# Layer-0 attention: row maxima of the 256- and 128-column chunks for four heads in one VectorE operation over four PSUM banks

## Chip, cores and metric

One Trainium2 chip, one core. Times are device microseconds (us) of one launch; a kernel's time is the median of its runs.

## The reference

Two transformer-like layers on an input of 16 sequences x 512 positions x 128 features. The change touches the attention of layer 0 alone (16 heads of 8 features, causal):

```python
q = einsum('bsd,hde->bhse', inputs, W_q) + b_q      # and k, v in the same way
scores = einsum('bhse,bhte->bhst', q, k) / sqrt(8)
scores = where(causal, scores, -inf)
attn = softmax(scores, axis=-1)
wv = einsum('bhst,bhte->bshe', attn, v).reshape(B, S, -1)
return wv @ W_o.T + b_o
```

Around it stand layer norms, a gated recurrence (layer 0's feed-forward part), layer 1's attention with relative positions, and a mixture of eight experts.

## The kernel before

The program is a sequence of stages; the one concerned is the attention of layer 0, from about 198 us to 700 us of the span. In it each engine runs a loop of its own, written out by hand, and semaphores tie the loops together. An engine's instructions run in their written order.

**Units.** The 16 heads of each of the 16 batches form 4 groups of 4 heads. A group is worked off in 6 units (`GU` = 6), so there are 64 groups and `NALL` = 384 units. `where(v)` gives for unit v its batch, its group, its kind c of chunk and its half hp of the group's heads (two heads, `ab` = 0 and 1, in each half). In a group the units stand as phases 0 to 5: phases 0 and 1 have c = 0 (the last 128 queries against all 512 keys), phases 2 and 3 have c = 2 (queries 128 to 255 against 256 keys), phases 4 and 5 have c = 1 (queries 256 to 383 against 384 keys, and the first 128 queries against 128 keys); even phases are half hp = 0, odd ones hp = 1.

**The loop of TensorE (PE), L597 to L607**, runs over u and issues in each turn:
- `scores(u)` (L543 to L567): the two heads' scores into two of the four PSUM banks of `psS`, banks 0 and 1 for even u, 2 and 3 for odd u; then the causal mask by two small matmuls (L561, L565). Their last one signals `s_done`. It waits until the maxima of unit u - 2, whose banks it overwrites, are taken (`max_done`, L549), and in phase 4 for `n_split`;
- in phase 2, the transposition of the maxima `NM` of the group before (L602) into a corner of `psS`, signal `nt_done`;
- `transposed_scores(u - 14)` (L569 to L581): keys against queries, now with the maximum as two more rows of the queries (`NP`, stored there by DMA), into one of three banks of `psST`, signal `st_done`. It waits for the first exponential of the unit before (`exp_done`, L575);
- in odd turns, `values(u - 18)` (L583 to L595): eight or sixteen fp32 matmuls of probabilities and values into `psO`, signal `pv_done`. In phase 1 it waits for `o_evac`.

**ScalarE (ACT), L611 to L619**: two exponentials for each unit, `psST` to `PR`. **GpSimd (POOL), L524 to L537**: the causal mask on the probabilities, and a normalisation for each group. **SyncE (SP), L486 to L497**: stores `NP` into the query rows, and loads the next batches' stacks.

**The loop of VectorE (DVE), L623 to L654**, in each turn u:
- in phase 0, `L630` (transposition of `psO`) and `L632` (reciprocal) for an earlier group, after its `pv_done`;
- the maxima of unit u (L633 to L640): after `s_done`, one `tensor_reduce` for each chunk, over the unit's two banks, into `NM`. The kind c = 0 has a chunk of 512 columns, c = 2 one of 256, c = 1 one of 384 and one of 128; so a group takes eight reductions. The last one of a unit signals `max_done`;
- in phase 1, the two-step split of the group before's transposed maxima (L646, L648), after `nt_done`, signal `n_split`;
- once a batch, `L654`, the transposition of the normalised outputs.

Of the kernel before, what the change touches and what calls it, by code (L numbers as in the profile page):

```python
# [11 lines left out]
ALU = mybir.AluOpType  # L12
ACT = mybir.ActivationFunctionType
AX = mybir.AxisListType

P = 128
# [30 lines left out]
GU = 2 * len(CHUNKS)  # L47
# [56 lines left out]
def program(nc, a, out):  # L104
    with ExitStack() as ctx:
        def sem(name):
            return ctx.enter_context(nc.semaphore(name))

        def sb(where, name, shape, dt=F32):
            return where.enter_context(nc.sbuf_tensor(name, shape, dt))  # L110

        def ps(where, name, shape, dt=F32):
            return where.enter_context(nc.psum_tensor(name, shape, dt))
# [333 lines left out]
        NM = sb(pb, "NM", [P, 2, 2, 2, NST])  # L447
        NP = sb(pb, "NP", [HG * NST, 2, P], BF16)
        psS = ps(pb, "psS", [P, 4, S])
# [5 lines left out]
        s_done, max_done, nt_done, n_split = (sem(n) for n in ("s_done", "max_done", "nt_done", "n_split"))  # L455
# [4 lines left out]
        def where(v):  # L460

            return v // BU, v // GU % NG, ORDER[v % GU // 2], v % 2

        def keys_of(c):

            return ([(0, 0, 0, S)], [(1, P, 0, 3 * P), (3, 3 * P, 3 * P, S)], [(2, 2 * P, 0, 2 * P)])[c]
# [4 lines left out]
        def rows(ab, n):  # L471

            return slice(64 * ab, 64 * ab + n)

        with nc.Block() as block:
# [63 lines left out]
            @block.tensor  # L539
            def _(pe):  # L540
                pe.wait_ge(em_ready, 1)

                def scores(u):  # L543
                    n, g, c, hp = where(u)
                    s = n % 2
                    if u % (BU // 2) == 0:
                        pe.wait_ge(qk_in[s][u % BU // (BU // 2)], 192 * (n // 2 + 1))
                    if u >= 2:
                        pe.wait_ge(max_done, u - 1)  # L549
                    if u % GU == 4 and u >= GU:  # L550
                        pe.wait_ge(n_split, u // GU * 2)
                    for qb, c0 in CHUNKS[c]:
                        c1 = c0 + (qb + 1) * P
                        for ab in range(2):
                            r = rows(ab, NROW)
                            nc.tensor.matmul(psS[:, 2 * (u % 2) + ab, c0:c1],  # L556
                                             QS[r, s, 2 * g + hp, qb * P:(qb + 1) * P],
                                             KS[r, s, 2 * g + hp, 0:(qb + 1) * P], start=True, stop=False)
                        for ab in range(2):
                            r = rows(ab, 64)  # L560
                            nc.tensor.matmul(psS[:, 2 * (u % 2) + ab, c1 - P:c1], EM[r, 0, :], EM[r, 2, :],  # L561
                                             start=False, stop=False)
                        for ab in range(2):
                            r = rows(ab, 64)
                            ins = nc.tensor.matmul(psS[:, 2 * (u % 2) + ab, c1 - 64:c1], EM[r, 1, :], EM[r, 3, 64:P],  # L565
                                                   start=False, stop=True)
                    ins.then_inc(s_done, 1)  # L567

                def transposed_scores(v):  # L569
                    n, g, c, hp = where(v)  # L570
                    s = n % 2
                    if v % GU == 0:
                        pe.wait_ge(max_in[g], 64 * (n + 1))
                    if v:
                        pe.wait_ge(exp_done, 2 * v - 1)  # L575
                    for kb, q0, c0, c1 in keys_of(c):
                        for ab in range(2):
                            r = rows(ab, NROW + 2)
                            ins = nc.tensor.matmul(psST[:, (2 * v + ab) % 3, c0:c1], KS[r, s, 2 * g + hp, kb * P:(kb + 1) * P],  # L579
                                                   QS[r, s, 2 * g + hp, q0:S], start=True, stop=True)  # L580
                    ins.then_inc(st_done, 1)  # L581

                def values(v):  # L583
                    n, g, c, _ = where(v)
                    if v % BU == 1:
                        pe.wait_ge(v_ready, n + 1)
                    if c == 0 and v > GU:
                        pe.wait_ge(o_evac, v // GU)
                    pe.wait_ge(masked, v + 1)
                    for kb, q0, c0, c1 in keys_of(c):  # L590
                        for h in range(HG):
                            ins = nc.tensor.matmul(psO[GW * h:GW * (h + 1), q0:S], VG[:, n % 2, kb, HG * g + h, :],  # L592
                                                   PR[:, (v - 1 + h // 2) % PRING, h % 2, c0:c1],
                                                   start=(c == 0), stop=(kb == 3))
                    ins.then_inc(pv_done, 1)  # L595

                for u in range(NALL + LAG_V):  # L597
                    if u < NALL:
                        scores(u)
                    if u >= GU and u % GU == 2:  # L600
                        pe.wait_ge(max_done, min(u - 1, NALL))
                        nc.tensor.transpose(psN, NM[:, (u // GU - 1) % 2].rearrange("p a h q -> p (a h q)"), ident[:, :])\  # L602
                          .then_inc(nt_done, 1)
                    if LAG_S <= u < NALL + LAG_S:
                        transposed_scores(u - LAG_S)
                    if u >= LAG_V and (u - LAG_V) % 2 == 1:
                        values(u - LAG_V)  # L607
# [13 lines left out]
            @block.vector  # L621
            def _(dve):
                for u in range(NALL + LAG_NORM + 1):  # L623
                    v = u - LAG_O
                    if v >= 0 and v % GU == GU - 1 and v < NALL:
                        j = v // GU
                        dve.wait_ge(pv_done, 3 * (j + 1))
                        if j >= 2:
                            dve.wait_ge(scaled, j - 1)
                        nc.vector.transpose(OB[:, j % 2].rearrange("p q r -> p (q r)"), psO[:, :]).then_inc(o_evac, 1)  # L630
                        dve.wait_ge(o_evac, j + 1)
                        nc.vector.reciprocal(RI[:, j % 2].unsqueeze(2), OB[:, j % 2, :, HD:HD + 1]).then_inc(inverted, 1)  # L632
                    if u < NALL:  # L633
                        _, _, c, hp = where(u)
                        dve.wait_ge(s_done, u + 1)
                        for qb, c0 in CHUNKS[c]:
                            ins = nc.vector.tensor_reduce(NM[:, u // GU % 2, :, hp, qb],  # L637
                                                          psS[:, 2 * (u % 2):2 * (u % 2) + 2, c0:c0 + (qb + 1) * P],
                                                          AX.X, ALU.max, negate=True)
                        ins.then_inc(max_done, 1)  # L640
                    if u >= GU and u % GU == 1 and u // GU <= NGB:
                        j = u // GU - 1
                        dve.wait_ge(nt_done, j + 1)
                        if j:
                            dve.wait_ge(max_in[(j - 1) % NG], 64 * ((j - 1) // NG + 1))
                        nc.vector.tensor_scalar(NP[:, 0, :], psN, GAIN, None, ALU.add).then_inc(n_split, 1)  # L646
                        dve.wait_ge(n_split, 2 * j + 1)
                        nc.vector.scalar_tensor_tensor(NP[:, 1, :], psN, GAIN, NP[:, 0, :],  # L648
                                                       ALU.add, ALU.subtract).then_inc(n_split, 1)
                    v = u - LAG_NORM  # L650
                    if v >= 0 and v % BU == BU - 1:
                        n = v // BU
                        dve.wait_ge(scaled, NG * (n + 1))
                        nc.vector.transpose(OT_all[:, n, :], ON[:, n % 2].rearrange("p q g e -> p (q g e)")).then_inc(turned, 1)  # L654
# [738 lines left out]
```

## Time and profile before

| | |
|---|---|
| median of 3 runs | 1661.2 us (1660.86 to 1665.41) |
| profiled execution, its own time | 1661.97 us |
| its span | 1660.2 us |
| busy share of the span: PE, DVE, ACT, POOL | 76%, 72%, 39%, 41% |
| mean granted TensorE clock over the span | 0.883 of full speed |
| reductions of L637 | 385.9 us in 512 instructions |

The shares are over all stages; the attention of layer 0 is about 500 of the 1660 us. Engines are PE (TensorE's matmuls), PEld (its weight loads, which overlap them), DVE, ACT, POOL and SP. An arrow "A<-B" in an instruction is what it writes and what it reads (all tiles carved from one buffer appear as BIG); an arrow ahead of an engine in a wait is what ended it. Ends of matmuls are modelled, so a matmul's duration is longer than the time for which it holds the engine.

### The profile page before, as it was taken

To read this page: it belongs to the slowest core of one execution; us is meant where nothing else is said; L and a number is where in the kernel's file an instruction comes from. 1 tells how busy PE (TensorE), PEld (TensorE's weight loads), DVE (VectorE), ACT (ScalarE), POOL (GpSimd) and SP (SyncE) were. 2 spreads that over 40 slices of the span, in tenths; PEclk is the share of its full clock that TensorE was granted. 3 is DMA by queue.
4 is the path that set the end of the run, shared out by engine and by line. 5 is a ranking of instruction groups with operands and counts; after the bars stand their busy time and mean duration, and the time that the engine had idled before them with its cause. 6 is when DMAs were issued, how large, how long until landed. Compare 5 with 4: busy or idle time off the path is not lost. (4 is left out here: it accounts for less than half of the span.)

```text
span 1660.2 us, 27939 instructions
## 1 busy us (share of the span) xinstructions
PE 1254.7 (76%) x9697; PEld 578.3 (35%) x9698; DVE 1199.6 (72%) x1918; ACT 641.7 (39%) x1378; POOL 678.6 (41%) x875
## 2 busy tenths in 40 slices
PE   5959789899988999858846744689699948888700
PEld 3525333333333333335511100123233326666500
DVE  5737589999999999757759999889877714444311
ACT  4626357777777777724421021001000013444300
POOL 4636434444444444433217700168466510000076
PEclk9979879999999999978867567789799979999955
DMA  3444322121122112000001100000000031111133
GB/s 86 112 126 112 111 102 56 45 61 57 46 57 56 46 59 58 5 7 1 1 11 51 48 1 0 0 0 0 0 1 0 0 117 45 47 44 47 34 98 103
DMA packets 78910, 76.92 MB, mean 46 GB/s; under 512 B 15692, under 2 KB 70348, under 8 KB 78668
## 3 DMA queue, kind: packets, MB, share of 16 engines
q1 hardware_dynamic: 74699, 67.01, 14.1%
q0 software_dynamic: 4096, 8.40, 1.7%
q8 instruction: 71, 1.16, 0.3%
q14 instruction: 44, 0.35, 0.1%
HBM read 44.43 MB, written 30.41 MB: 45 GB/s over the span
## 5 line engine op out<-in xcount | busy, mean ns | idle before, releaser
L618 ACT ACTIVATE BIG<-psST 128x512 f32<-128x512 f32 (+1 forms) x768 | 361.8, 523 | 158.4 <-PE psST L579 145.8
L637 DVE TENSOR_REDUCE NM<-psS 128x2 f32<-128x1024 f32 (+3 forms) x512 | 385.9, 804 | 25.8 <-PE psS L565 25.8
L529 POOL TENSOR_SCALAR_AFFINE_SELECT BIG<-BIG 128x256 f32<-128x256 f32 x512 | 201.9, 406 | 277.3 <-ACT BIG L618 277.0
L882 POOL TENSOR_TENSOR BIG<-BIG 128x2048 f32<-128x2048 f32 x32 | 172.4, 5387 | 206.5 <-DVE BIG L1040 206.5
L1040 DVE SCALAR_TENSOR_TENSOR BIG<-BIG,relv,psA 128x1024 f32<-128x1024 f32 (+1 forms) x144 | 160.3, 1159 | 49.3 <-PE psA L1101 47.9
L592 PE MATMUL psO<-BIG 128*32 128x512 f32 (+3 forms) x2048 | 178.5, 443 | 0.3 <-POOL BIG L529 0.2
L556 PE MATMUL psS<-BIG 48*128 48x512 bf16 (+3 forms) x1024 | 151.2, 310 | 34.4 <-DVE NM L637 21.2
L1310 POOL DMA_INDIRECT HX<-sorted_y,pos x64 | 60.5, 946 | 261.0 <-DMA sorted_y<-BIG 241.8
L579 PE MATMUL psST<-BIG 50*128 50x512 bf16 (+3 forms) x1024 | 136.1, 303 | 32.7 <-ACT BIG L618 8.4
L1111 PE MATMUL psY<-BIG,WC 128*128 128x512 f32 x256 | 134.1, 651 | 4.6 <-ACT BIG L917 3.2
L1220 DVE SCALAR_TENSOR_TENSOR BIG<-BIG,psGU 128x352 f32<-128x352 f32 x72 | 37.5, 521 | 133.2 <-ACT BIG L1251 133.2
L1282 PE MATMUL psGU<-BIG 128*128 x288 | 106.2, 492 | 22.0 <-issue 18.9
L556 PEld LDWEIGHTS psS<-BIG 48*128 48x128 bf16 x1024 | 49.9, 94 | 164.0 <-DVE NM L637 141.9
L561 PE MATMUL psS<-BIG 64*128 64x128 bf16 x1024 | 106.0, 222 | 0.0
L1085 PE MATMUL psA<-BIG,uo_h 128*32 128x512 f32 x256 | 53.0, 915 | 60.1 <-DVE BIG L975 60.1
L565 PE MATMUL psS<-BIG 64*128 64x64 bf16 x1024 | 93.9, 191 | 0.0
L1085 PE MATMUL psA<-PQ,uo_h 128*32 128x256 f32 x512 | 60.9, 561 | 33.7 <-DVE PQ L975 30.0
L877 POOL DMA_INDIRECT sorted_x<-HX,pos x64 | 68.4, 1069 | 42.9 <-DVE eb L959 23.7
L975 DVE SCALAR_TENSOR_TENSOR PQ<-BIG,relk 128x1024 f32<-128x1024 f32 (+3 forms) x88 | 82.1, 1001 | 0.3
L917 ACT ACTIVATE BIG<-psY,bout 128x2048 f32<-128x2048 f32 x4 | 7.9, 1967 | 189.7 <-PE psY L1111 189.7
L1111 PEld LDWEIGHTS psY<-BIG,WC 128*128 128x128 f32 x256 | 46.3, 200 | 90.4 <-issue 82.2
L1101 PE MATMUL psA<-OT_all,spread 32*128 32x512 f32 x256 | 60.9, 734 | 22.1 <-DVE BIG L1040 18.9
(159 smaller groups left out, 2059.1 us busy)
## 6 DMA issues: line engine op xcount, KB each, us to landing
q_stack<-BIG SPq DMA_DIRECT2D x32, 192.0 KB, 2.7
k_stack<-BIG SPq DMA_DIRECT2D x32, 192.0 KB, 3.0
BIG<-q_stack SPq DMA_DIRECT2D x64, 96.0 KB
BIG<-k_stack SPq DMA_DIRECT2D x64, 96.0 KB
sorted_x<-BIG SPq DMA_DIRECT2D x8, 576.0 KB, 5.5
BIG<-sorted_x SPq DMA_DIRECT2D x72, 64.0 KB, 1.8
sorted_y<-BIG SPq DMA_DIRECT2D x72, 64.0 KB, 1.6
X<-in_x SPq DMA_DIRECT2D x16, 256.0 KB, 3.5
```

The lines of the kernel that those rows point to most:

```text
L529: ins = nc.gpsimd.affine_select(block_of, block_of, [[0, 2], [1, P]], ALU.is_ge, 0.0, base=0, channel_multiplier=-1)
L556: nc.tensor.matmul(psS[:, 2 * (u % 2) + ab, c0:c1], QS[r, s, 2 * g + hp, qb * P:(qb + 1) * P], KS[r, s, 2 * g + hp, 0:(qb + 1) * P], start ...
L561: nc.tensor.matmul(psS[:, 2 * (u % 2) + ab, c1 - P:c1], EM[r, 0, :], EM[r, 2, :], start=False, stop=False)
L579: ins = nc.tensor.matmul(psST[:, (2 * v + ab) % 3, c0:c1], KS[r, s, 2 * g + hp, kb * P:(kb + 1) * P], QS[r, s, 2 * g + hp, q0:S], start=Tr ...
L592: ins = nc.tensor.matmul(psO[GW * h:GW * (h + 1), q0:S], VG[:, n % 2, kb, HG * g + h, :], PR[:, (v - 1 + h // 2) % PRING, h % 2, c0:c1], s ...
L618: nc.scalar.activation(PR[:, v % PRING, ab, 0:w], psST[:, (2 * v + ab) % 3, 0:w], ACT.Exp)\
L637: ins = nc.vector.tensor_reduce(NM[:, u // GU % 2, :, hp, qb], psS[:, 2 * (u % 2):2 * (u % 2) + 2, c0:c0 + (qb + 1) * P], AX.X, ALU.max, n ...
L882: nc.gpsimd.tensor_tensor(PV[:, k % 3, 0], PV[:, k % 3, 0], PV[:, k % 3, 1], ALU.add).then_inc(pv_added, 1)
L1040: ins = nc.vector.scalar_tensor_tensor(PV[:, k % 3, g, a0:a1, :], keys(VT1, k0 + 2 * (a0 - i0), a1 - a0), relv1[:, delta + MAXREL:delta + ...
L1085: ins = nc.tensor.matmul(psA1[32 * i:32 * i + 32, t % 4, s], heads1[:, r, :], (PQ0, PQ1)[half][:, r, i, :], start=(r == 0), stop=(r == 1))
L1111: ins = nc.tensor.matmul(psY1[:, i, :], wout[:, :], PV[:, k % 3, 0, i, :], start=(cc == 0), stop=(cc == HB - 1))
L1282: ins = nc.tensor.matmul(psGU[:, s, c, 0:FI], XBT[:, s, :], GUWf[:, bass.ds(e * (2 * FI) + c * FI, FI)], start=True, stop=True)
```

## The change

Phases 2 and 3 share one reduction, issued in phase 3 over the four banks; phases 4 and 5 keep their own reduction of 384 columns each and share one of 128 columns, issued at the end of phase 5. `max_done` is raised by 2 at once in phases 3 and 5. The scores of unit u, which overwrite the banks of unit u - 2, wait accordingly for both units of a pair where unit u - 2 is of kind 1 or 2.

```diff
@@ scores(u), TensorE
                     if u >= 2:
-                        pe.wait_ge(max_done, u - 1)
+                        pe.wait_ge(max_done, u - 1 if where(u - 2)[2] == 0 else (u - 2) // 2 * 2 + 2)
@@ maxima, VectorE
                         dve.wait_ge(s_done, u + 1)
+                        m = NM[:, u // GU % 2]
                         for qb, c0 in CHUNKS[c]:
-                            ins = nc.vector.tensor_reduce(NM[:, u // GU % 2, :, hp, qb],
-                                                          psS[:, 2 * (u % 2):2 * (u % 2) + 2, c0:c0 + (qb + 1) * P],
-                                                          AX.X, ALU.max, negate=True)
-                        ins.then_inc(max_done, 1)
+                            if qb >= 2:
+                                ins = nc.vector.tensor_reduce(m[:, :, hp, qb],
+                                                              psS[:, 2 * (u % 2):2 * (u % 2) + 2, c0:c0 + (qb + 1) * P],
+                                                              AX.X, ALU.max, negate=True)
+                            elif hp:
+                                four = psS[:, :, c0:c0 + (qb + 1) * P].rearrange("p (h a) s -> p h a s", h=2)
+                                ins = nc.vector.tensor_reduce(m[:, :, :, qb].rearrange("p a h -> p h a"), four,
+                                                              AX.X, ALU.max, negate=True)
+                        if c == 0:
+                            ins.then_inc(max_done, 1)
+                        elif hp:
+                            ins.then_inc(max_done, 2)
```

## Rows read from the trace of the kernel before

**Rows 1.** Busy time, granted clock and DMA by stretch: the stage, its start.
```profile
core 0: us, PE busy (x) PEld busy (x) DVE busy (x) ACT busy (x) POOL busy (x), PEclk, DMA share, GB/s
240.00:690.00 450.00, 406.30 (x5634) 170.76 (x5626) 426.91 (x711) 328.59 (x698) 212.22 (x538) 1.00 0.18 52
210.00:240.00 30.00, 23.37 (x275) 9.95 (x279) 23.15 (x39) 16.01 (x35) 8.38 (x22) 0.74 0.23 82
```

**Rows 2.** Groups by shape, 220 to 690 us: busy us, mean ns of one.
```profile
L637 DVE TENSOR_REDUCE NM<-psS 128x2 f32<-128x1024 f32 x121 | 138.5, 1186 | 0.0
...
L637 DVE TENSOR_REDUCE NM<-psS 128x2 f32<-128x512 f32 x120 | 76.1, 671 | 0.0
...
L637 DVE TENSOR_REDUCE NM<-psS 128x2 f32<-128x256 f32 x122 | 50.2, 412 | 0.0
...
L654 DVE STREAM_TRANSPOSE OT_all<-BIG 128x512 f32<-128x512 f32 x14 | 9.7, 690 | 0.0
```

**Rows 3.** Waits, 220 to 690 us: us in total, times, longest us.
```profile
PEld psS L556 <- DVE NM L637: 133.6, 236, 1.7
...
PEld psST L579 <- ACT BIG L618: 44.1, 166, 0.6
DVE NM L637 <- PE psS L565: 19.1, 47, 0.9
...
PEld psST L579 <- DMA BIG<-NP: 5.8, 9, 1.7
```

**Rows 4.** Timeline of DVE in one plain group: start us, duration us.
```profile
517.83 0.71 DVE L630 STREAM_TRANSPOSE BIG<-psO 128x512 f32<-128x512 f32 x1
...
518.74 2.29 DVE L637 TENSOR_REDUCE NM<-psS 128x2 f32<-128x1024 f32 x2
...
521.45 1.27 DVE L637 TENSOR_REDUCE NM<-psS 128x2 f32<-128x512 f32 x2
523.06 2.49 DVE L637 TENSOR_REDUCE NM<-psS 128x2 f32<-128x768 f32 x4 [0.34 <-PE psS L565]
525.46 0.71 DVE L630 STREAM_TRANSPOSE BIG<-psO 128x512 f32<-128x512 f32 x1
```

**Rows 5.** Timeline of PE in the same group.
```profile
517.20 0.39 PE L556 MATMUL psS<-BIG 48*128 48x512 bf16 x2
...
517.51 0.38 PE L579 MATMUL psST<-BIG 50*128 50x384 bf16 x4
...
518.59 0.39 PE L579 MATMUL psST<-BIG 50*128 50x384 bf16 x4
518.91 1.06 PE L592 MATMUL psO<-BIG 128*32 128x512 f32 x8
519.96 0.28 PE L556 MATMUL psS<-BIG 48*128 48x256 bf16 x2
...
520.47 0.39 PE L579 MATMUL psST<-BIG 50*128 50x512 bf16 x2
...
521.56 0.39 PE L579 MATMUL psST<-BIG 50*128 50x512 bf16 x2
521.88 0.64 PE L592 MATMUL psO<-BIG 128*32 128x256 f32 x8
522.45 0.34 PE L556 MATMUL psS<-BIG 48*128 48x384 bf16 x2
...
523.82 1.07 PE L592 MATMUL psO<-BIG 128*32 128x384 f32 x16
524.83 0.39 PE L556 MATMUL psS<-BIG 48*128 48x512 bf16 x2
```

**Rows 6.** Timeline of DVE: L630 of the first group and of the 61st.
```profile
231.06 0.71 DVE L630 STREAM_TRANSPOSE BIG<-psO 128x512 f32<-128x512 f32 x1
...
695.97 0.68 DVE L630 STREAM_TRANSPOSE BIG<-psO 128x512 f32<-128x512 f32 x1
```

**Rows 7.** Groups by shape, a reduction of a later stage with 64 outputs.
```profile
L925 DVE TENSOR_REDUCE OT_all<-LOG 128x64 f32<-128x512 f32 x1 | 0.7, 686 | 4.6 <-DMA OT_all<-in_iotab 4.6
```

## Prediction

> **What bounds the kernel now.** I read the stage's busy times first, then the groups of instructions by shape, then the waits, then one plain group engine by engine. The change lies in the layer-0 attention stage, where VectorE (DVE) is busy 426.9 of 450 us and TensorE (PE) 406.3 of 450, at a granted clock of 1.00 [rows 1]. That looks like a DVE bound, but the waits say otherwise: DVE still stands 19.1 us waiting for scores (psS) that PE hasn't made, PE stands 133.6 us waiting for maxima and 44.1 us for exponentials [rows 3].
>
> One group of four heads is six units; call its phases 0 to 5 (chunks of 512, 512, 256, 256, 384+128, 384+128 columns). S is a unit's scores on PE (L556), R its maximum on DVE (L637), T a transposed-scores step (L579, 14 units behind), V a values step (L592, 18 behind, in phases 1, 3, 5). A plain group lasts 7.63 us (L630 at 517.83 and 525.46 [rows 4]). What closes on itself in it is a loop over three engines:
> - R0 starts 518.74, S2 starts 519.96 once R0's banks are free: 1.22
> - S2 to the T after it (520.47): 0.51 [rows 5]
> - that T to the next (521.56), which waits for the first exponential of it: 1.09
> - T to V (521.88) 0.32; V to S4 (522.45) 0.57; S4 to R4 (523.06) 0.61
> - R4 to L630 (525.46), four reductions back to back: 2.40; L630 to the next R0 0.91 (517.83 to 518.74) [rows 4]
>
> Sum 7.63, the whole period. So DVE has a hole before R4 (0.34 us in the timeline), and what is saved in R2 and R3 isn't on the loop. Only R4 to R0 and R0 itself are DVE work on it.
>
> **What the change does, part by part.**
> (a) R2 and R3 become one operation after S3; the two 128-column maxima of units 4 and 5 become one at the end of unit 5. Two instructions fewer in each of 64 groups, the same elements. What one is worth: two 512-element reductions take 1.27 us together, one of 1024 elements 1186 ns on the mean, so a join of these two saves 0.08 [rows 4, 2]. Two 256-element ones are 412 ns each and one of 512 is 671: 0.15 by the durations, but a duration overlaps the next start (2 x 671 is 1.34, seen 1.27; four with 2048 elements in all take 2.49 where 2 x 1186 is 2.37), so less: four in 2.49 against two of the same elements in 2.29 makes 0.10 for each. I take 0.07 of 0.05 to 0.10. Both joins are 0.14 a group, 9 us in 64 groups if both lay on the bound. The first lies in DVE's hole: nothing. The second is on the loop: -0.07, 4 us. The output grows from 2 to 4 values; a reduction of 512 elements to 64 values took 686 ns [rows 7] against 671 for 2 values, so that is nothing, 15 ns at most. A four-bank read isn't in the trace; I bound it by nothing and by what the join saves (0.07).
> The Trainium skill (Perfetto Trace Analysis, Optimizing Scalar/DVE Operations) puts the overhead of an operation on PSUM at about 125 ns and says that grouping helps where the engine is saturated: by that page a join is worth nearly twice the 0.07, 16 us in all for 128 of them if DVE set the end (an estimate). The same section says that where the engine isn't saturated but causes bubbles on others, breaking up instructions lets work complete sooner, which is against this change.
> (b) S4 must wait for the joined R3. Now it starts at 522.45, right after V, when R2 is long done. Joined, R2+R3 can start only when S3 is there: S3 and L648 both end about 521.45 [rows 4, 5], so the start is hardly moved; it ends 1.21 later, 522.66 to 522.70, and S4 starts 0.06 after that, some 0.3 late in a schedule otherwise unmoved. Queued behind S4 on PE are T, S5, T and V; DVE waits for S4.
> (c) The next group's S0 must wait for the joined 128-column maximum, the last thing that DVE does in the group; now it waits only for unit 4 and starts at 524.83, 0.63 before L630 does. This is the costly wait. L630 and L632 (0.91) cover S0's own 0.5 for R0. They don't cover what stands behind S0 in PE's queue: T, S1, T, V, and only then S2, which R1's successor needs. In the trace PE is free of V just as R0 ends (V starts 518.91 and holds PE for 1.01, as the later V from 523.82 to S0 at 524.83: 519.92; R0 starts 518.74 and is about 1.17 long: 519.91; S2 starts 519.96 [rows 4, 5]): there is no slack. So S0 a microsecond late makes V and S2 late, then the transposed maxima (L602), T, the exponential, V, S4, R4.
> (d) The new loop runs from S0 to S0, by rows: S0 to T 0.31; T to T (through the exponential) 1.08; T to V 0.32; V to S2 1.01 (as V at 523.82 to S0 at 524.83, same columns); S2 to T 0.51; T to T 1.09; T to V 0.32; V to S4 0.57; S4 to R4 0.61 [rows 5, 4]; R4 to the end of the joined maximum 2.41 (2.40 less the saved 0.07, and 0.08 for its end, which comes after the point where a successor could start: 523.06 + 2.49 against 525.46); to S0 0.06. Sum **8.29**. Here R2+R3 ends at about the moment at which V lets S4 start, so (b) and (c) don't add up.
>
> **The sum.** L630 stands at 231.06 and, 60 groups on, at 695.97 [rows 6]: 464.9 us, 7.75 on the mean. The excess over 7.63 is L654 (690 ns [rows 2], every fourth group, of which the hole hides all but 0.19: 2.8 us in 15 groups) and late NP transfers (5.8 us of waits [rows 3], about 4.3 in the time). In the changed kernel the stretch from the end of R2+R3 to R4 is 0.67 or more, so it hides L654 whole; T of a group comes 1 us later after its NP store than now, so most of the late transfers are covered: I leave 0.5. So 60 x 8.29 = 497.4, plus 0.5, less 464.9: +33.0. The groups before 231.06, at a granted clock of 0.74 [rows 1] and in part held by transfers, lose the overlap of S with R as well: bounds 0 and +4 (four groups at up to 1 us); I take +1.5. The last units after 695.97 hold no R: nothing. The other stages only move. Sum +34.5 on the profiled execution's 1661.97: 1696.5. The median shown, 1661.2, is 0.8 lower: 1695.7. A measurement here can tell about 0.3% (5 us) from no change.
>
> **Rivals.**
> *Only the first wait bites* (0.14). If S0's lateness is absorbed before S2, the loop is R0 to R2+R3 2.71 (518.74 to 521.45), 1.21, 0.06, 0.61, 2.33, 0.91: 7.83. 60 x 7.83 = 469.8, with 2.5 of late transfers and 1.5 at the start, less 464.9: +8.9, 1670. Against it: V and S2 have no slack now.
> *The waits cost nothing* (0.05), the other side. This needs V to be done by R0's end although S0 starts 1 us later: then S0's wait hides behind L630 and L632, S4's behind V, and the old loop stands. Then only the second join counts, 60 x 0.07 = 4: 1657, within 0.3% or just faster. It decides at S2: it must start at R0's end (1.22 after R0's start). Against it speaks the same lack of slack; for it, that the old loop has DVE's 0.91 between the groups as a cover.
> *DVE is the bound after all* (0.02): both joins count, -9: 1652. The 19.1 us of waits for scores [rows 3] speak against. With the 125 ns of the Trainium skill's page on trace analysis, it would be 1645.
> *A four-bank reduction costs as much as the two it replaces* (0.06), so the edit doesn't do what it says: the loop is 0.07 longer, +4: 1700.
> *The clock falls* (0.06). Before each S0 PE now stands idle: S4 to S0 becomes 0.61 + 2.41 + 0.06 = 3.08 where its work takes 2.38 (522.45 to 524.83), so 0.7 us a group that it doesn't idle now. Of the loop's 8.29 us, 2.47 are DVE's and 2.17 waits for exponentials; the other 3.65 at most double at the lower level, 1.2 GHz. In a quarter of the groups that is 15 x 3.65 = 55 us: 1751. Against it: the clock stood at 1.00 through the whole stage, a PE wait of 1.7 us for a late transfer included [rows 1, 3]. The Trainium skill (TensorE: Matmul & The Clock Gate, HAM oscillation) tells of kernels whose clock goes back to the low level at every wait between bursts; the trace shows waits here that didn't do it.
>
> **Numbers.** The forecast has 0.66, and 0.01 is left for no change at all by something not seen. The range for 8 in 10 takes in the first rival, from 1668, and ends at 1712: from 1695.7 up 4 for the four-bank read, 3 for the start, 4 if late transfers stay as they are, and 5 for small errors of the eleven terms of the loop (0.08 a group). Faster 0.02 (DVE the bound), same 0.06 (the waits cost nothing, or no change), slower 0.92.
>
> **What would show it.** Right: plain groups of 8.2 to 8.3 us from L630 to L630; S0 starting 0.06 after the last reduction of a group; V of phase 1 ending about a microsecond after R0; S2 waiting for nothing on DVE; DVE's busy time down by 4 to 12 us with its waits for psS grown to 20 to 60 us; 384 reductions instead of 512, of 1024 elements from four banks at 1.16 to 1.21 us; the clock at 1.00. Wrong: a period of 7.8 to 7.9 with S2 still released by R0 (first rival), 7.6 (second), a joined reduction above 1.25, or a clock under 1.00.

## The result, and the profile after

The changed kernel takes 1704.5 us (median of 4 runs, 1702.6 to 1707.7), the kernel before 1661.05 (a fourth run added to the three above): a ratio of 1.0257, 95% interval 1.0234 to 1.028. The forecast was 1695.7, range 1668 to 1712. Its profiled execution took 1702.55 us with a span of 1700.7, against 1661.97 and 1660.2: 40.6 us more, and that is what the traces can explain. S, R, T and V with the number of the phase are those of the prediction: scores, maximum, transposed scores and values; in the changed kernel R is at L639, a joined one at L644.

Where the time went is read from one instruction, L630, which stands once in each group. These are its first and its 61st start, to be held against [rows 6] (timeline of DVE, changed kernel):

```profile
233.25 0.71 DVE L630 STREAM_TRANSPOSE BIG<-psO 128x512 f32<-128x512 f32 x1
...
736.01 0.71 DVE L630 STREAM_TRANSPOSE BIG<-psO 128x512 f32<-128x512 f32 x1
```

Sixty groups now take 502.8 us and took 464.9: +37.8. The start of the stage adds 2.2 (233.25 against 231.06). From the 61st L630 to the end of the span it is 964.7 us against 964.2. So all of the loss lies in this stage but these 0.5 us.

Busy times and granted clock of the stage, changed kernel, columns as in [rows 1]:

```profile
240.00:690.00 450.00, 360.41 (x5202) 161.97 (x5200) 399.41 (x553) 302.99 (x644) 196.05 (x497) 1.00 0.18 50
```

Every engine is less busy than before (PE 360 for 406, DVE 399 for 427), and the clock is 1.00 as it was. No engine became the bound; the work waits more. Which wait it is shows in one group. DVE first, a group without the batch's transposition (timeline of DVE, changed kernel):

```profile
543.00 0.68 DVE L644 TENSOR_REDUCE NM<-psS 128x4 f32<-128x512 f32 x1
543.60 0.71 DVE L630 STREAM_TRANSPOSE BIG<-psO 128x512 f32<-128x512 f32 x1
...
544.51 2.29 DVE L639 TENSOR_REDUCE NM<-psS 128x2 f32<-128x1024 f32 x2
547.07 0.28 DVE L655 TENSOR_SCALAR NP<-psS 16x128 bf16<-16x128 f32 x1 [0.27 <-PE psS L602]
...
547.69 1.23 DVE L644 TENSOR_REDUCE NM<-psS 128x4 f32<-128x1024 f32 x1
549.59 1.82 DVE L639 TENSOR_REDUCE NM<-psS 128x2 f32<-128x768 f32 x2 [0.67 <-PE psS L565]
551.33 0.68 DVE L644 TENSOR_REDUCE NM<-psS 128x4 f32<-128x512 f32 x1
551.93 0.70 DVE L630 STREAM_TRANSPOSE BIG<-psO 128x512 f32<-128x512 f32 x1
```

Then PE in the same group:

```profile
543.74 0.39 PE L556 MATMUL psS<-BIG 48*128 48x512 bf16 x2 [0.65 <-DVE NM L644]
...
544.06 0.38 PE L579 MATMUL psST<-BIG 50*128 50x384 bf16 x4
...
545.13 0.39 PE L579 MATMUL psST<-BIG 50*128 50x384 bf16 x4 [0.39 <-ACT BIG L618]
545.46 1.06 PE L592 MATMUL psO<-BIG 128*32 128x512 f32 x8
546.45 0.28 PE L556 MATMUL psS<-BIG 48*128 48x256 bf16 x2
...
546.96 0.39 PE L579 MATMUL psST<-BIG 50*128 50x512 bf16 x2
...
548.05 0.39 PE L579 MATMUL psST<-BIG 50*128 50x512 bf16 x2 [0.49 <-ACT BIG L618]
548.37 0.64 PE L592 MATMUL psO<-BIG 128*32 128x256 f32 x8
548.98 0.34 PE L556 MATMUL psS<-BIG 48*128 48x384 bf16 x2
...
552.16 0.39 PE L556 MATMUL psS<-BIG 48*128 48x512 bf16 x2 [0.74 <-DVE NM L644]
```

S0 (543.74) waits 0.65 us for the joined 128-column maximum, whose end is 543.68 (543.00 plus 0.68), and the next one 0.74. In the kernel before, S0 started 0.63 us ahead of L630; now it starts 0.14 behind. R0's end (544.51 plus 1.16, 545.67) releases nobody: PE is still in V, and S2 starts at 546.45 without a wait on DVE. On DVE the longer loop shows as a new hole of 0.27 us, before L655, and as a hole before R4 that has grown from 0.34 to 0.67. The group is 8.33 us long, from L630 to L630; the next one is 8.40 (551.93 to 560.33), and so they alternate, 8.33 and 8.41 by their medians.

The sums of the waits show the same from another side. First two rows of the kernel before, 220 to 690 us, that go with [rows 3], then the changed kernel, 240 to 690 us (us in total, times, longest us):

```profile
PE psS L556 <- DVE NM L637: 16.0, 72, 0.3
...
PE psST L579 <- ACT BIG L618: 3.7, 9, 0.5
```

```profile
PEld psST L579 <- ACT BIG L618: 74.8, 160, 0.6
PEld psS L556 <- DVE NM L644: 49.2, 80, 0.9
PE psST L579 <- ACT BIG L618: 47.1, 107, 0.5
PEld psS L556 <- DVE NM L639: 45.3, 54, 0.8
...
PE psS L556 <- DVE NM L644: 37.9, 56, 0.7
DVE NM L639 <- PE psS L565: 27.4, 41, 0.7
...
DVE NP L655 <- PE psS L602: 17.0, 54, 0.4
```

The stretches differ, 470 and 450 us, but what moved is clear. PE's waits for maxima in its weight loads have fallen from 133.6 to 94.5, while those of its matmuls have risen from 16.0 to 37.9; the waits for exponentials have risen from 44.1 to 74.8 and from 3.7 to 47.1. The loss isn't more waiting for maxima in total, but waiting at a place where T, its exponential and V stand behind it.

### The profile page after: what moved, and what is told of

Same layout as the page of the kernel before. It is cut to its first block and busy times, and to the rows that moved or that the text cites. A ratio compares the mean times of both kernels' runs of the same rounds, so it can differ in the third digit from the quotient of the medians.

```text
span 1700.7 us, 27875 instructions
## 1 busy us (share of the span) xinstructions
PE 1240.2 (73%) x9697; PEld 584.4 (34%) x9698; DVE 1204.1 (71%) x1790; ACT 641.8 (38%) x1378; POOL 680.6 (40%) x875
## 3 DMA queue, kind: packets, MB, share of 16 engines
q8 instruction: 71, 1.16, 0.3%
## 5 line engine op out<-in xcount | busy, mean ns | idle before, releaser
L639 DVE TENSOR_REDUCE NM<-psS 128x2 f32<-128x1024 f32 (+1 forms) x256 | 263.4, 1071 | 43.2 <-PE psS L565 42.4
L644 DVE TENSOR_REDUCE NM<-psS 128x4 f32<-128x1024 f32 (+1 forms) x128 | 122.1, 954 | 4.0 <-PE psS L565 1.4
```

The costliest lines, as they stand in the source:

```text
L639: ins = nc.vector.tensor_reduce(m[:, :, hp, qb], psS[:, 2 * (u % 2):2 * (u % 2) + 2, c0:c0 + (qb + 1) * P], AX.X, ALU.max, negate=True)
L644: ins = nc.vector.tensor_reduce(m[:, :, :, qb].rearrange("p a h -> p h a"), four, AX.X, ALU.max, negate=True)
```

## The experiments

The experiments' edits are shown against the changed kernel where nothing else is said. Totals of one kernel differ by several us from run to run (the kernel before lay between 1656 and 1673 us over the experiments). The stage is steadier: each experiment is therefore read by its group (L630 to L630, median of its place in the cycle of four) and by the time of 60 groups, and the total is given beside them. The times of groups come from one profiled execution of each kernel; a few groups in it can be longer than the rest (in e12 one takes 10.48 us, with a wait of 2.7 us for a late transfer, and is in its 453.2).

| kernel | plain group, us | 60 groups, us | median, us | ratio to before (95%) |
|---|---|---|---|---|
| before | 7.63 | 464.9 | 1661.05 | |
| the change | 8.33 / 8.41 | 502.8 | 1704.5 | 1.0257 (1.0234 to 1.028) |
| e1: 256 joined alone | 8.06 | 483.5 | 1682.2 | 1.0117 (1.0069 to 1.0166) |
| e2: 128 joined alone | 8.29 / 8.37 | 499.8 | 1701.7 | 1.0225 (1.018 to 1.027) |
| e3: 128 joined, issued first | 7.57 | 458.6 | 1659.4 | 0.9965 (0.9941 to 0.9989) |
| e4: change, one wait for scores | 8.29 / 8.38 | 500.9 | 1705.2 | 1.0233 (1.0187 to 1.0278) |
| e5: change, other order of waits | 8.32 | 500.0 | 1702.7 | 1.0235 (1.0205 to 1.0264) |
| e8: change, T ahead of S0 | 8.00 | 480.5 | 1680.8 | 1.0098 (1.0069 to 1.0128) |
| e10: e1, one wait for scores | 8.03 | 481.8 | 1681.3 | 1.0124 (1.0086 to 1.0161) |
| e11: e10, signal raised by 1 | 7.96 | 477.7 | 1681.1 | one run, no interval |
| e9: e3, V ahead in phase 3 | 7.41 | 450.4 | 1651.0 | 0.9923 (0.9899 to 0.9946) |
| e12: e3, V ahead everywhere | 7.41 | 453.2 | 1655.0 | 0.9938 (0.9915 to 0.996) |
| e13: before, V ahead everywhere | 7.36 | 449.3 | 1653.2 | 0.994 (0.9917 to 0.9962) |
| e14: before, V ahead in phase 3 | 7.34 to 7.42 | 452.6 | 1651.0 | 0.9913 (0.9884 to 0.9942) |

**e1 and e2: one join at a time.** In e1 the 128-column maxima stay separate, in e2 the 256-column ones (the lines on `then_inc` follow suit and are left out):

```diff
-                            if qb >= 2:
+                            if qb != 1:      # e1
+                            if qb >= 1:      # e2
...
-                        pe.wait_ge(max_done, u - 1 if where(u - 2)[2] == 0 else (u - 2) // 2 * 2 + 2)
+                        pe.wait_ge(max_done, u - 1 if where(u - 2)[2] != 2 else (u - 2) // 2 * 2 + 2)    # e1
+                        pe.wait_ge(max_done, u - 1 if where(u - 2)[2] != 1 else (u - 2) // 2 * 2 + 2)    # e2
```

e1: 

> Only the two 256-column maxima are joined; the 128-column ones stay separate, so S0 waits for unit 4 alone, as in the kernel before. My theory (the wait at S0 and what stands behind it in PE's queue carries most of the loss): the loop is R0 to the joined maximum 2.71, 0.10 for the extra wait instruction seen at L635, 1.22, 0.06, S4 to R4 0.61, 2.40, L630 to R0 0.91 = 8.0 us a group, 1676 to 1680 us. Rival (the wait at S4 carries most): 8.3 us a group, about 1697 and more. Rival (the joined operation costs nothing in waits, all is hidden behind V): 7.63, 1661.

e2: 

> Only the two 128-column maxima are joined, at the end of unit 5 as in the changed kernel; the 256-column ones stay separate. My theory: the loop through S0 stays whole, 8.25 to 8.35 us a group, every second group 0.08 longer, 1698 to 1702 us, so nearly the whole loss; the first join adds only 0.03 to 0.05 a group to it. Rival (the two waits add up): about half of the loss is gone, 1680.

Measured: 8.06 and 8.29 / 8.37 us. e2 alone has 34.9 of the change's 37.8 us, e1 alone 18.6, and together they aren't 53.5: the loops don't add up, the longer one counts. In every second group e2 has the period of the loop that was summed term by term, 8.29. These are e2's first and 61st L630 (timeline of DVE):

```profile
232.60 0.70 DVE L630 STREAM_TRANSPOSE BIG<-psO 128x512 f32<-128x512 f32 x1
...
732.37 0.70 DVE L630 STREAM_TRANSPOSE BIG<-psO 128x512 f32<-128x512 f32 x1
```

**e3: the same join, with the order of two operations changed.** The 256-column maxima stay separate, as in e2. Unit 5 takes the joined 128-column maximum first and its own of 384 columns after it; each raises `max_done` by 1 (these lines are left out), and PE's wait is that of the kernel before:

```diff
-                        for qb, c0 in CHUNKS[c]:
+                        for qb, c0 in (CHUNKS[c][::-1] if hp else CHUNKS[c]):
...
-                        pe.wait_ge(max_done, u - 1 if where(u - 2)[2] == 0 else (u - 2) // 2 * 2 + 2)
+                        pe.wait_ge(max_done, u - 1)
```

> Only the 128-column maxima are joined, but in unit 5 the joined one is issued ahead of the 384-column one and releases unit 4's banks at once, so S0 can start 1.54 us after R4 starts (0.87 + 0.67) and not 2.41. My theory: S0 is then bound by V again, the loop of the kernel before stands less one instruction, 7.56 us a group, 1655 to 1659 us. Rival (a four-bank maximum disturbs PE or costs more than it saves): 1661 or more.

Measured: 7.57 us a group, 6.3 us less than the kernel before in 60 groups, ratio 0.9965. The four-bank operation on the 128-column chunks is kept, and e2's loss is gone. So for this join neither the read over four banks nor the larger operation cost the time, but the place at which its signal comes. First and 61st L630 of e3 (timeline of DVE):

```profile
231.32 0.70 DVE L630 STREAM_TRANSPOSE BIG<-psO 128x512 f32<-128x512 f32 x1
...
689.95 0.68 DVE L630 STREAM_TRANSPOSE BIG<-psO 128x512 f32<-128x512 f32 x1
```

**e8: what stands behind S0 in the queue.** The changed kernel, with PE's T of phase 0 issued ahead of S0:

```diff
+                    if LAG_S <= u < NALL + LAG_S and u % GU == 0:
+                        transposed_scores(u - LAG_S)
                     if u < NALL:
                         scores(u)
...
-                    if LAG_S <= u < NALL + LAG_S:
+                    if LAG_S <= u < NALL + LAG_S and u % GU:
```

> The changed kernel, but in phase 0 PE issues the transposed scores ahead of S0, so they and their exponential no longer stand behind the wait for the joined maximum. My theory (the loss comes from what is queued behind S0): S0 to the T before V shrinks from 1.39 to 0.62 us, the loop through S0 to 7.56, and the loop through the joined 256-column maximum takes over: 2.71 + 0.10 + 1.22 + 0.06 + 0.61 + 2.33 + 0.91 = 7.95 us a group, 1675 to 1681 us. Rival (S0's own wait, or the four-bank read, is the cost): 8.3 to 8.4 us stay.

Measured: 8.00 us, 22.2 us less in 60 groups. S0 still waits for the joined maximum, but T and its exponential run meanwhile (timeline of PE, e8):

```profile
546.52 0.39 PE L579 MATMUL psST<-BIG 50*128 50x384 bf16 x4
547.24 0.39 PE L556 MATMUL psS<-BIG 48*128 48x512 bf16 x2 [0.32 <-DVE NM L646]
...
547.55 0.38 PE L556 MATMUL psS<-BIG 48*128 48x512 bf16 x2
...
547.86 0.38 PE L579 MATMUL psST<-BIG 50*128 50x384 bf16 x4
548.17 1.07 PE L592 MATMUL psO<-BIG 128*32 128x512 f32 x8
```

From S0 to the second T it is 0.62 us, where the changed kernel has 1.39 (543.74 to 545.13). The bound is then the other loop, through the joined 256-column maximum, for which S4 waits 0.33 us in this group; the period is 0.05 above that loop's sum of 7.95.

**e4 and e5: the two small terms that the forecast lacked.** e4 leaves out the wait for unit 2's scores, which no instruction follows:

```diff
-                        dve.wait_ge(s_done, u + 1)
+                        if c != 2 or hp:
+                            dve.wait_ge(s_done, u + 1)
```

> The changed kernel without the wait for unit 2's scores, which the wait for unit 3's covers. My theory: the joined 256-column maximum starts 0.10 us earlier in each group, but it and V release S4 within 0.03 us of each other, so 0.03 a group, 1 to 3 us in all: 1701 to 1704. Rival (the joined maximum is what holds the loop): 0.10 a group, 6 us: 1697 to 1698.

e5 has `scores` wait for `max_done` first and for `qk_in`, which is asked in every second group, after it:

```diff
+                    if u >= 2:
+                        pe.wait_ge(max_done, u - 1 if where(u - 2)[2] == 0 else (u - 2) // 2 * 2 + 2)
                     if u % (BU // 2) == 0:
                         pe.wait_ge(qk_in[s][u % BU // (BU // 2)], 192 * (n // 2 + 1))
-                    if u >= 2:
-                        pe.wait_ge(max_done, u - 1 if where(u - 2)[2] == 0 else (u - 2) // 2 * 2 + 2)
```

> The changed kernel with the two waits ahead of S0 written in the other order: max_done first, qk_in (every twelfth unit, so every second group) after it. In the changed kernel the wait for the maxima then stands in an instruction of its own, 51 ns, and S0 starts 0.14 us after the last maximum where the other groups take 0.06. My theory: that is what makes every second group 8.41 us where the others take 8.33; with the order changed all take 8.33, 30 x 0.083 = 2.5 us less in the stage. Rival (the 0.08 is the wait for the stack's transfer itself, or a fetch of code): 8.41 and 8.33 stay.

e4's groups are 0.031 us shorter, as expected (1.8 us in 60 groups). Its total, 1705.2 us, is above the 1701 to 1704 that were expected, and above the changed kernel's: in its profiled execution, the longest of its four, what follows the 61st L630 took 972.0 us against 964.7. The total can't judge a change of this size. In e5 the alternation is gone, all groups take 8.32, and the 60 are 2.8 us shorter. With two waits ahead of S0, the one written last, for `max_done`, stands in an instruction of its own, of 51 ns. The kernel before has it too, but there it is over while PE is still in V (524.39 to 524.44, where V runs from 523.82 and S0 starts at 524.83), and it cost nothing. In the changed kernel it ends last, and costs 0.08 us in every second group.

**e10 and e11: why the joined 256-column maximum starts late.** In e1 this operation starts 0.35 us after L657's start, where the kernel before needed 0.21 to its next reduction. e10 is e1 with e4's edit; e11 also raises `max_done` by 1 for the pair, and PE's counts follow. The lines of e11 that matter, against e10:

```diff
-                        pe.wait_ge(max_done, u - 1 if where(u - 2)[2] != 2 else (u - 2) // 2 * 2 + 2)
+                        pe.wait_ge(max_done, taken(u - 2))
...
-                            ins.then_inc(max_done, 2)
+                            ins.then_inc(max_done, 1)
...
+        def taken(v):
+            return v // GU * (GU - 1) + (1, 2, 3, 3, 4, 5)[v % GU]
```

> The kernel in which only the 256-column maxima are joined (8.06 us a group), without the wait for unit 2's scores. Here the joined maximum is on the loop by itself, so the wait instruction should show in full. My theory: 0.10 a group, 7.96 us, 6 us less. Rival (the late start of the joined maximum has another cause, as the four-bank pattern): 8.06 stays.

> The kernel with only the 256-column maxima joined and one wait (8.03 us a group), and the joined maximum raises max_done by 1 and not by 2 (PE's counts are adapted). With the step of 2 its wait stands in an instruction of its own, 21 ns, and it starts 0.11 us after the last matmul that it needs. My theory: with a step of 1 the wait goes back into the reduction and the start comes 0.06 to 0.07 earlier: 7.96 to 7.97 us a group. Rival (a four-bank reduction starts later by itself): 8.03 stays.

Measured: 8.06, 8.03, 7.96. The expectation of e10 was wrong: the second wait is worth 0.03, not 0.10. The other 0.07 is the signal's step: e10's reduction, which raises the signal by 2, has its wait in an instruction of its own of 21 ns, and e11's has none. The same operation in the three kernels (timeline of DVE; e1, e10, e11):

```profile
540.97 0.28 DVE L657 SCALAR_TENSOR_TENSOR NP<-psS,NP 16x128 bf16<-16x128 f32 x1
541.32 1.23 DVE L644 TENSOR_REDUCE NM<-psS 128x4 f32<-128x1024 f32 x1
```

```profile
555.59 0.28 DVE L658 SCALAR_TENSOR_TENSOR NP<-psS,NP 16x128 bf16<-16x128 f32 x1
555.92 1.23 DVE L645 TENSOR_REDUCE NM<-psS 128x4 f32<-128x1024 f32 x1
```

```profile
554.18 0.28 DVE L661 SCALAR_TENSOR_TENSOR NP<-psS,NP 16x128 bf16<-16x128 f32 x1
554.43 1.23 DVE L648 TENSOR_REDUCE NM<-psS 128x4 f32<-128x1024 f32 x1
```

0.35, 0.33 (0.32 in most groups), 0.25. The duration, 1.23 us, is the same in all. The 0.04 that are left to the kernel before's 0.21 go with S3, for which its separate maximum of unit 2 needn't wait: in e11 the last matmul of S3 ends at 554.39, and the joined maximum starts 0.04 later.

**e9, e12, e13, e14: is the join worth anything on a faster loop?** In the loop of the kernel before, V stands in PE's queue behind a T that waits for an exponential. These kernels issue V ahead of T, in phase 3 alone (e9, e14) or in all odd phases (e12, e13), with e3's join (e9, e12) and without any (e13, e14). The edit of phase 3, which is the whole of e14 against the kernel before:

```diff
+                    if u % GU == 3 and u >= LAG_V:
+                        values(u - LAG_V)
                     if LAG_S <= u < NALL + LAG_S:
                         transposed_scores(u - LAG_S)
-                    if u >= LAG_V and (u - LAG_V) % 2 == 1:
+                    if u >= LAG_V and (u - LAG_V) % 2 == 1 and u % GU != 3:
                         values(u - LAG_V)
```

e9: 

> The kernel with the 128-column maxima joined and issued first in unit 5 (7.57 us a group), and in phase 3 PE issues V ahead of T, so V runs while PE waits for the exponential. My theory: S4 starts 0.35 us earlier (S3 0.22, V 0.57, T 0.22 after R1's end), and DVE, whose starts in a group sum to 7.15, becomes nearly the bound: 7.20 to 7.25 us a group, 1634 to 1642 us. Rival (the loop isn't the one that I read): 7.57 stays.

e12: 

> 128-column maxima joined and issued first in unit 5, and V ahead of T in phases 1, 3 and 5. With V ahead in phase 3 alone a group took 7.405 us and DVE still waited in phase 1. My theory: PE now hides V behind the exponential in every phase and DVE's own starts bound the group: 7.16 us, every fourth 7.78; 60 groups in 439 us, 26 less than the kernel before, about 1636 to 1640 us by its median on this chip. Rival (PE's own order of exponentials bounds it): 7.40 stays.

e13: 

> The kernel before, no maximum joined, with V ahead of T in phases 1, 3 and 5. My theory: DVE bound as well, with one instruction more: 7.22 us a group, every fourth 7.85, 0.06 to 0.07 a group (4 us) more than with the 128-column maxima joined first: this is what a join is worth where DVE sets the end. Rival (by 125 ns for each operation): 7.28. Rival (PE's order bounds it): 7.4 to 7.5 as with the join, no difference between them.

e14: 

> The kernel before, no maximum joined, with V ahead of T in phase 3 alone. With the 128-column maxima joined first the same order gave 7.405 us a group, held by PE's chain of exponentials, and 7.76 in every fourth. My theory: a join is worth 0.06 to 0.07 only where DVE sets the end, so here plain groups take 7.40 to 7.42 as well and only every fourth is longer, 7.82: 1 us of difference in the stage, 0.992 to 0.994 of the kernel before. Rival (the join carries part of that gain): 7.47 a group, 4 us more.

All four beat the kernel before, by 0.6 to 0.9%, and their intervals overlap: which of them is best can't be told. The order does it, not the join. The expected 7.20 of e9, 7.16 of e12 and 7.22 of e13 weren't reached. DVE is idle for 0.15 us a group in e12's trace, but two of its starts come late (timeline of DVE, a plain group and one with the batch's transposition):

```profile
520.04 2.30 DVE L639 TENSOR_REDUCE NM<-psS 128x2 f32<-128x512 f32 x3
522.35 0.69 DVE L644 TENSOR_REDUCE NM<-psS 128x4 f32<-128x512 f32 x1
...
529.27 0.91 DVE L639 TENSOR_REDUCE NM<-psS 128x2 f32<-128x768 f32 x1
530.11 0.66 DVE L644 TENSOR_REDUCE NM<-psS 128x4 f32<-128x512 f32 x1
```

In the plain group R4 (521.38, inside the x3) starts 0.74 us after R3 (520.64), where a maximum that isn't held follows after 0.60, as R3 itself does (0.60 after 520.04). The joined maximum starts 0.97 after R4, where one that isn't held follows after 0.88 (the kernel before), and after 0.84 in the group in which L662 has pushed DVE back. Both start 0.04 after the last matmul of the scores that they need: S4's ends at 521.34, S5's at 522.31, and S5 stands behind a T that waits 0.29 us for its exponential. The 0.14 and the 0.10 make the expected 7.16 into 7.40. e13 has the 0.14 alone, on top of its 7.22: 7.36. So PE's order holds both kernels, as the rival said: 7.41 us with the join, 7.36 without.

In every fourth group no reduction starts late, and DVE does set the end: there e12 takes 7.75 and e13 7.81, and so do e3 and the kernel before (7.75 and 7.81). 0.06 us is what this join is worth on a DVE bound. The Trainium skill (Perfetto Trace Analysis, Optimizing Scalar/DVE Operations) puts the overhead of a DVE operation on PSUM at about 125 ns; an operation saved would be worth twice what is measured here if all of it counted (an estimate), and the measurement decides. e14's fourth groups take 7.85 to 7.87, where 7.82 was expected and e9's take 7.76. Of these 0.09 to 0.11 us, 0.03 to 0.05 are a later start of L648 behind R1, which e9 doesn't have, so this pair is no clean measure of the join.

## Why the prediction was right, and where it was off

The side, the mechanism and the place came as forecast; the sum missed by 8.8 us of the median (1704.5 against 1695.7), 6.0 of the profiled execution's own time (1702.55 against 1696.5).

- *What bounds the kernel.* The loop over PE, ACT and DVE, with DVE at 95% and yet not the bound: shown by e13 and e14, which change only PE's order and save 15.6 and 12.3 us in 60 groups.
- *The loop through S0*, 8.29 us: e2 measured 8.29 in every second group. That isn't luck: its terms, read from e2's trace, lie within about 0.01 of those of the sum (V to S2 1.00, for instance, T to T 1.07 and 1.08, R4 to the joined end 2.42). That T and its exponential behind S0 are what makes it long is shown by e8. That V is on it too is read from the trace (S2 follows V without a wait on DVE, 0.78 us after R0's end where about 1 was forecast) and not tried by itself.
- *The two waits don't add up*: right (e1 and e2 against the change).
- *"R2+R3 ends at about the moment at which V lets S4 start"*: off by 0.04 us a group. The operation starts 0.10 later than I assumed, 0.03 for the second wait and 0.07 for the step of 2 (e10, e11), and its mean is 1226 ns where I took 1.21 us. Of that, 0.03 to 0.04 reached the loop, 2.2 us in 60 groups (8.29 in e2, 8.33 in the change).
- *"To S0 0.06"*: right in every second group. In the others it is 0.14 to 0.15, by an instruction that existed before and was hidden (e5): 2.5 us. The step named DVE's end and PE's start and didn't look at what the sequencer does between them.
- *The cost of the four-bank read*: 1226 ns for 1024 elements and 682 for 512, against 1186 and 671 of two banks. 1226 lies above the 1.16 to 1.21 us that were to be seen, and 0.04 over the two-bank operation, where 0.07 was the bound; the rival of the costly read fell, as e3 keeps what its join saves.
- *The clock*: 1.00 through the stage, with waits of 0.65 to 0.74 us before each S0. The rival fell; how much idle time it would take, no run here shows.
- *The first rival*: had S0's wait not bitten, 7.83 a group. e8, where T no longer stands behind that wait, takes 8.00. e1, which has only the other wait, takes 8.06, and e11, the same without the two small terms, 7.96; less the 0.07 of the second join, which these two lack, that is 7.99 and 7.89. So this rival's price was too low by 0.16 to 0.17, of which 0.10 are the two small terms.
- *Start and late transfers*: 2.2 us where I took 1.5. Two groups of the 60 were long, by 0.36 us each against others of their place: 0.7 where I left 0.5. L654 (now L663) is hidden whole, as forecast: every fourth group is no longer than the others.
- *What was to be seen*: DVE's busy time was to fall by 4 to 12 us and rose by 4.5 (1199.6 to 1204.1). I had counted the durations of the instructions removed, and these did fall: the reductions' durations sum to 396 us (256 x 1071 ns and 128 x 954) against 412 (512 x 804). But busy time counts overlapping ones once, and in the slower kernel less of them overlaps. DVE's waits for psS did grow, to 27.4 and 17.0 us, within the 20 to 60.

The terms above sum to 2.2 + 2.5 + 0.2 + 0.7 = 5.6 of the 6.0, and the rest of the program took 0.5 more. The other 2.8 of the median is the distance between the medians and the profiled executions, which for the kernel before alone spreads over more than that.

## What to carry to other kernels

Before operations over several buffers are joined, ask when each buffer was given back before and when it is now, and list what stands in the consumer's queue behind the instruction that waits for it: here an instruction saved was worth 0.06 us where it counted, and one late release cost 0.7 us a group. If a joined operation must be, issue it as soon as its last input is there and give its buffers back by themselves, ahead of the work that needs no join (from 1.0225 of the kernel before in e2 to 0.9965 in e3, by the order of two operations). An engine at 95% wasn't the bound here: it had a hole at the same place in three groups of four, and the order of another engine's queue was worth more (15.6 us in 60 groups, e13) than the join on the busy one (6.3, e3).

## What the runs showed of the hardware

- A reduction that raises its semaphore by 2 had its wait in an instruction of its own (21 ns, e10) and started 0.11 us after the last matmul that it needed; the same one raising it by 1 started 0.07 us earlier (e11).
- A second wait ahead of the same reduction cost 0.03 us more on DVE (the wait instruction took 50 ns and not 21; e1 and e10). On PE a second wait cost 0.08 us where the one that ends last stood in an instruction of its own, and nothing with the two written in the other order (e5).
- A VectorE reduction that reads four PSUM banks costs about what one of the same elements over two banks does: 1226 against 1186 ns for 1024 elements, 682 against 671 for 512.
- What follows the 61st L630, some 960 us that no edit was aimed at, varied by 10 us between the profiled executions (963 to 973). In the loop most groups repeated within 0.02 us at their place in the cycle of four, apart from a few long ones.
